# A recommender kernel on one core: linear products first in TensorE's tile, the rest between gram products, the MLP ahead of the third transposes, the four partial sums added on VectorE

### What does this kernel compute?

```python
B, F, V, E, D1, DD, L2 = (2048, 32, 6250, 64, 256, 16, 128)
emb = tables[jnp.arange(F)[None, :], sparse]
Lz = jnp.einsum('bfe,dfe->bd', emb, Wz) + bz
inner = jnp.einsum('bie,bje->bij', emb, emb)
Lp_inner = jnp.einsum('bij,dij->bd', inner, Wpi) + bpi
s = emb.sum(axis=1)
outer = s[:, :, None] * s[:, None, :]
Lp_outer = jnp.einsum('bij,dij->bd', outer, Wpo) + bpo
L1 = Lz + Lp_inner + Lp_outer + B1
deep_x = jnp.concatenate([L1, dense], axis=1)
h = jnp.tanh(deep_x @ W1 + b1)
h = jnp.tanh(h @ W2 + b2)
out = (h @ W3 + b3)[:, 0]
```

### What does the change do?

TensorE's step begins with half of the linear products (16 of 32), ahead of the sums; a quarter of them stands after the first two gram groups, the last quarter after the third. The transposes of the first quarter move behind the last gram group, those of the second into the middle of the outer contraction, and those of the third behind the third layer, just ahead of the fourth. A new VectorE reduction adds the four partial sums into `s_half`, so that the sums take 2 matmuls in place of 8. VectorE and ScalarE move all four gram groups first, and ScalarE spreads the third quarter after the last layer's output.

```diff
@@ -77,6 +77,7 @@
         xg = sb("xg", [P, 2, HB, F])
         gram = sb("gram", [P, JW, TB])
         s_part = sb("s_part", [P, NQ, HB])
+        s_half = sb("s_half", [P, HB])
         s_twice = sb("s_twice", [P, TB])
         rot_pairs = sb("rot_pairs", [P, 2, NR, TB])
         s_rot = rot_pairs[:, 0]
@@ -116,6 +117,7 @@
         lin_ready = sem("lin_ready")
         spread = sem("spread")
         part_ready = sem("part_ready")
+        half_ready = sem("half_ready")
         s_summed = sem("s_summed")
         gram_done = sem("gram_done")
         gram_lo_moved = sem("gram_lo_moved")
@@ -200,12 +202,11 @@
                 mm.then_inc(transposed, 1)
 
             def sum_halves(t):
-                pe.wait_ge(part_ready, quarter(t, NQ - 1))
+                pe.wait_ge(half_ready, t + 1)
                 pe.wait_ge(y_ready, t + 1)
-                for j in range(NQ):
-                    for h in range(2):
-                        mm = nc.tensor.matmul(ps_s[:, h * HB:(h + 1) * HB], stack_sb[:, h, :], s_part[:, j, :],
-                                              start=(j == 0 and h == 0), stop=(j == NQ - 1 and h == 1))
+                for h in range(2):
+                    mm = nc.tensor.matmul(ps_s[:, h * HB:(h + 1) * HB], stack_sb[:, h, :], s_half[:],
+                                          start=(h == 0), stop=(h == 1))
                 mm.then_inc(s_summed, 1)
 
             def grams(t, parity, g):
@@ -276,22 +277,23 @@
 
             def step(t, parity, use, last=False):
                 b, before = t - 1, 1 - parity
+                contract_linear(b, before, 0, LIN // 2)
                 sum_halves(b)
                 grams(b, before, 0)
                 grams(b, before, 1)
-                contract_linear(b, before, 0, LIN // 2)
+                contract_linear(b, before, LIN // 2, 3 * LIN // 4)
                 grams(b, before, 2)
+                contract_linear(b, before, 3 * LIN // 4, LIN)
+                grams(b, before, 3)
                 transposes(t, parity, use, 0)
-                contract_linear(b, before, LIN // 2, LIN)
-                grams(b, before, 3)
-                transposes(t, parity, use, 1)
                 contract_inner(b, 0, INN)
                 contract_outer(b, 0, OUT // 2)
-                transposes(t, parity, use, 2)
+                transposes(t, parity, use, 1)
                 contract_outer(b, OUT // 2, OUT)
                 layer1(b)
                 layer2(b)
                 layer3(b)
+                transposes(t, parity, use, 2)
                 if last:
                     contract_linear(t, parity, 0, LIN // NQ * (NQ - 1))
                 transposes(t, parity, use, 3)
@@ -377,10 +379,15 @@
 
             def quarter_sum(t, parity, j):
                 dve.wait_ge(spread, quarter(t, j))
-                if j == 0 and not (isinstance(t, int) and t == 0):
-                    dve.wait_ge(s_summed, t)
                 nc.vector.reduce_sum(s_part[:, j, :], xg[:, parity, :, j * CQ:(j + 1) * CQ],
                                      AX_X).then_inc(part_ready, 1)
+
+            def sum_quarters(t):
+                dve.wait_ge(part_ready, quarter(t, NQ - 1))
+                if not (isinstance(t, int) and t == 0):
+                    dve.wait_ge(s_summed, t)
+                nc.vector.reduce_sum(s_half[:], s_part[:].rearrange("p j b -> p b j"),
+                                     AX_X).then_inc(half_ready, 1)
 
             def gram_lo(t, g):
                 gram_moves_may_start(dve, t, g)
@@ -401,18 +408,17 @@
 
             def step(t, parity):
                 b = t - 1
-                gram_lo(b, 0)
-                gram_lo(b, 1)
-                gram_lo(b, 2)
+                sum_quarters(b)
+                for g in range(NQ):
+                    gram_lo(b, g)
                 quarter_in(t, parity, 0)
-                gram_lo(b, 3)
+                form_pairs(b)
                 quarter_sum(t, parity, 0)
-                form_pairs(b)
                 quarter_in(t, parity, 1)
                 quarter_sum(t, parity, 1)
+                bias_l1(b)
                 quarter_in(t, parity, 2)
                 quarter_sum(t, parity, 2)
-                bias_l1(b)
                 quarter_in(t, parity, 3)
                 quarter_sum(t, parity, 3)
 
@@ -432,6 +438,7 @@
             with dve.Fori(0, NT // 2 - 1) as u:
                 step(u * 2 + 2, 0)
                 step(u * 2 + 3, 1)
+            sum_quarters(NT - 1)
             for g in range(NQ):
                 gram_lo(NT - 1, g)
             form_pairs(NT - 1)
@@ -480,16 +487,14 @@
             def step(t, parity):
                 b = t - 1
                 sums_to_sbuf(b)
-                gram_hi(b, 0)
-                gram_hi(b, 1)
-                gram_hi(b, 2)
+                for g in range(NQ):
+                    gram_hi(b, g)
                 spread_quarter(t, parity, 0)
-                gram_hi(b, 3)
                 spread_quarter(t, parity, 1)
-                spread_quarter(t, parity, 2)
                 tanh1(b)
                 tanh2(b)
                 store_y(b)
+                spread_quarter(t, parity, 2)
                 spread_quarter(t, parity, 3)
 
             act.wait_ge(id_loaded, 2 * DMA_INC)
```

### What did one profiled run look like?

The page is one execution under the profiler, slowest core; times in us unless marked ns, Lnnn a source line. Parts: engine busy times, 40 slices in busy tenths (PEclk is TensorE's granted clock), DMA queues, the critical chain, the costliest instruction groups (busy, mean ns, idle before and its releaser), DMA issues.

```text
span 766.7 us, 11697 instructions
## 1 busy us (share of the span) xinstructions
PE 583.8 (76%) x4448; PEld 533.3 (70%) x4448; DVE 281.6 (37%) x723; ACT 331.9 (43%) x858; POOL 483.6 (63%) x516
## 2 busy tenths in 40 slices
PE   0118978686987868698786879878686987868967
PEld 0108878585877858588685859768585976868856
DVE  1135334162433426243341614425162433516150
ACT  0245345263534536353452634445264534536250
POOL 6777777777777777777777777777777675000000
PEclk9999869697796978989696987959697797978988
DMA  8636354363636336363643636354363635103030
GB/s 294 200 27 88 27 73 41 31 84 27 86 27 81 32 30 83 26 86 26 69 44 30 83 27 86 26 69 44 30 83 26 81 26 68 16 3 57 1 61 1
DMA packets 55209, 44.07 MB, mean 57 GB/s; under 512 B 9715, under 2 KB 46467, under 8 KB 54659
## 3 DMA queue, kind: packets, MB, share of 16 engines
q0 software_dynamic: 16384, 16.81, 26.4%
q1 hardware_dynamic: 38804, 26.99, 17.2%
HBM read 42.70 MB, written 1.06 MB: 57 GB/s over the span
## 4 chain that ended last, share of the span: by engine, by line
PE 56%; ACT 21%; DVE 12%; issue 6%; POOL 4%; DMA 1%; ACTq 0%; DVEq 0%; SPq 0%
ACT xg L451 14%; PE ps_l L238 10%; PE ps_g L221 9%; PE ps_l L229 9%; PE ps_l L249 9%; PE ps_mlp L207 7%; ACT gram L332 5%; DVE linT L376 4%; POOL emb L185 4%; DVE gram L332 4%; PE ps_t L198 3%; PE ps_mlp L260 3%; DVE s_part L382 3%; PE ps_mlp L267 2%; PE ps_mlp L257 2%
## 5 line engine op out<-in xcount | busy, mean ns | idle before, releaser
L185 POOL DMA_INDIRECT emb<-tables,row_of x512 | 483.4, 944 | 163.6 <-issue 155.1
L451 ACT COPY xg<-linT 64x256 f32<-64x256 f32 x256 | 161.8, 632 | 187.6 <-DVE linT L376 185.3
L332 DVE COPY gram<-ps_g 32x64 f32<-32x64 f32 x512 | 137.5, 268 | 165.3 <-PE ps_g L221 156.5
L332 ACT COPY gram<-ps_g 32x64 f32<-32x64 f32 x512 | 138.2, 270 | 66.9 <-PE ps_g L221 60.8
L249 PE MATMUL ps_l<-rot_pairs,wpo_sb 128*128 128x128 f32 (+1 forms) x1088 | 132.9, 278 | 0.0
L249 PEld LDWEIGHTS ps_l<-rot_pairs,wpo_sb 128*128 128x128 f32 (+1 forms) x1088 | 126.3, 192 | 4.0
L229 PE MATMUL ps_l<-linT,wz_sb 128*128 128x128 f32 x1024 | 127.8, 285 | 0.8 <-DVE linT L376 0.8
L229 PEld LDWEIGHTS ps_l<-linT,wz_sb 128*128 128x128 f32 x1024 | 123.3, 201 | 4.2 <-issue 2.9
L207 PE MATMUL ps_mlp<-s_part,stack_sb 128*128 128x64 f32 x256 | 57.0, 415 | 67.4 <-DVE s_part L382 57.9
L238 PE MATMUL ps_l<-gram,wpi_sb 128*128 128x128 f32 x512 | 79.4, 329 | 35.6 <-ACT gram L332 35.6
L376 DVE COPY linT<-ps_t 128x512 f32<-128x512 f32 x64 | 44.0, 688 | 166.5 <-PE ps_t L198 166.0
(11 more groups left out here) (28 smaller groups left out, 127.2 us busy)
## 6 DMA issues: line engine op xcount, KB each, us to landing
rot_pairs<-s_scratch SPq DMA_DIRECT2D x16, 544.0 KB
emb<-tables,row_of POOLq DMA_INDIRECT x512
rot_pairs<-s_scratch SPq DMA_DIRECT2D x16, 512.0 KB
wpo_sb<-wpo_a SPq DMA_DIRECT2D x1, 2176.0 KB, 17.5
rot_pairs<-wpo_b SPq DMA_DIRECT2D x1, 2176.0 KB, 23.4
wz_sb<-wz_t SPq DMA_DIRECT2D x1, 2048.0 KB, 9.6
wpi_sb<-wpi_t SPq DMA_DIRECT2D x1, 1024.0 KB, 12.2
s_scratch<-s_twice SPq DMA_DIRECT2D x16, 64.0 KB, 1.8
```

What stands on the lines that cost most here:

```text
L185: nc.gpsimd.indirect_dma_start(out=emb[:, parity, c, :], out_offset=None, in_=rows, in_offset=bass.IndirectOffsetOnAxis(ap=row_of[:, t * F ...
L332: last = copy(dst, src)
L451: last = nc.scalar.copy(xg[g * E:(g + 1) * E, parity, :, f0:f0 + KQ], src.rearrange("p k b -> p b k"))
```

### What were the times without the change?

| what | before |
|---|---|
| time, median of 3 (lowest to highest) | 770.45 us (766.96 to 771.33) |
| profiled execution: time / span | 768.49 us / 766.7 us |
| busy: PE / DVE / ACT / POOL | 583.8 (76%) / 281.6 (37%) / 331.9 (43%) / 483.6 us (63%) |
| PE waits for `s_part` at the sums (L207) | 57.9 us, 14 times |
| PE waits for `gram` at the inner contraction (L238) | 35.6 us, 16 times |
| copy of a transposed quarter (L376), VectorE | 64 times, mean 688 ns |
| spread of a quarter (L451), ScalarE | 256 copies, four to a quarter, mean 632 ns |
| chain that ended last, by engine | PE 56%, ACT 21%, DVE 12%, issue 6%, POOL 4% |

### Faster or slower?

Faster: a run takes 7.2% less time than it did.

The changed kernel takes 714.18 us (median of 4 runs, 713.73 to 714.36), the kernel before 769.57 us (4 runs): a ratio of 0.928, 95% interval 0.925 to 0.931. That is 55 us less; 25 us less were predicted, and the time lies under the range of 727 to 758 us.

What follows compares the result with a forecast made beforehand. TensorE is on most of a tile's 45.34 us chain, with gram moves pacing the shortened stretch. 7.0 us off the stretch less 4.8 at the end: 2.2, counted as 1.8 over 14 periods, 25 us; 745 us, range 727 to 758.

Steps and rivals of the forecast that it cites:

- a clock that stays up: Through grams and inner contraction, it could save more than the forecast; given as a reason for the range, 727 to 758 us.
- The stretch from sums to inner contraction: From a tile's sums to its inner contraction: 20.2 us before, inner contraction starting near 13.2 us after, so 7.0 us less.
- the sums' 3.67 us: At the sums on TensorE: 16 matmuls of 3.67 us become 4, about 0.9 us.
- The gram moves: Between sums and inner contraction: they set the pace, 2.3 us per group; TensorE delays the third and fourth by about 1 us.
- The discount: On the net per tile: 2.2 us counted as 1.8 us over 14 periods, since other tiles are a little shorter.
- The end: At the tile's end: third and fourth quarter pass one after the other, with the new reduction and handovers about 4.8 us more.
- the linear products fit into the wait: Ahead of the sums: the linear products at the front fit into the wait even at half speed, 7.7 us.
- The last tile: At the end of the run: the last tile gains nothing, while the first gains about 1 us.
- The strongest way to the other side: Sums to inner contraction: loses only 2.8 us, outweighed by 4.8 at the end; 798 us; chance of slower 0.06.

### Why was the prediction wrong?

The direction was right, and so were the work that moves and the end that it costs; the gain was twice the forecast. The main cause of the measured 55 us: in the mean of 14 tiles, from one tile's sums to the next, 5.63 us of work left the path between sums and inner contraction (half of the linear products went into the wait ahead of the sums, the sums shrank from 16 matmuls to 4, one quarter's transposes moved), TensorE's low clock cost 2.77 us less, and the tile's end grew by 4.60 us. With 0.07 us elsewhere that is 3.73 us net, 14 times. As the end takes back most of the work, the larger part of the gain is the clock.

The step that failed is the clock, which the sum put at nothing. It read every price from one tile, kept the inner contraction at that tile's 5.44 us, and named a clock that stays up only as a reason for its range, which gave it 18 us at most. Of the 1.93 us a tile that were missing (3.73 against 1.8), about 0.7 are the stretch from sums to inner contraction, 0.7 the way from inner to outer contraction, 0.4 a discount and 0.2 the end.

- **The stretch from sums to inner contraction.** The prediction took 7.0 us off it, paced by the gram moves. Measured in the mean of 14 tiles: 20.60 to 12.90 us, 7.70 off. The tile that it read had 20.20 us, 0.4 less than the mean, and it put the new stretch at 13.2 us, 0.3 too high. Two runs split the loss. With unread products that keep TensorE busy until the sums, the granted clock was 1.00 through the stretch, which then took 16.83 us in the old kernel and 11.20 us in the new one. So 5.63 us are work that is gone from it, and 2.07 us are clock, whose price in the stretch fell from 3.77 to 1.70 us. The 7.0 us held some 1.4 us of that without naming it, as they counted the sums' 3.67 us at 1.2 GHz as work (1.99 us at 2.4 GHz); that the term came near is in part luck. The gram moves alone did not set the pace: in one tile of the changed kernel VectorE stood idle for 1.42 us in all ahead of the third and fourth group, waiting for TensorE, where the prediction had about 1 us.
- **The clock at the inner contraction, the term that the sum lacked.** From inner to outer contraction the mean fell by 0.70 us, with the same work: about 5.27 us in 9 of the first 14 tiles before, in 2 after, and about 3.65 us in nearly all others (one of 5.18 us after is a wait for `pairs`, not the clock). The contraction itself fell from 4.86 to 4.04 us in the mean.
- **The discount.** From 2.2 us of one tile the forecast went down to 1.8, since other tiles have shorter periods before. That was the wrong way: the tile read had the longest period of the 14, 45.34 us, but the five tiles with 44.5 to 44.6 us and a fast inner contraction only have the low clock elsewhere, in a stretch of 20.9 to 21.1 us. Against the mean period after, 41.05 us, they lost 3.5 us too.
- **The end.** Third and fourth quarter pass one after the other: 4.8 us predicted, 4.60 measured (5.58 to 10.18 us). With the third quarter's transposes put back ahead of the layers the end was 6.43 us and the kernel took 690.6 us, and with VectorE's addition alone the end grew by 0.54 us, so the term is what it was said to be. That the linear products fit into the wait was right too.
- **The last tile.** It was to gain nothing; the step into it gained 7.5 us and its tail 1.4. The first sums came 6.3 us later, and the first period was 6.0 us shorter, which the 14 periods hold already.
- **The strongest way to the other side** (the moves, with fewer products over them, let the stretch lose only 2.8 us) did not come: the stretch lost 7.70 us, as the moves still overlap TensorE's later gram groups.

The parts by themselves: VectorE's addition alone gave 741.8 us and 1.82 us a tile, the new order alone 743.2 us and 1.87 us a tile; together they make the 3.73 us of the whole nearly up. The new order pays only by the products in the wait: with these 16 put back behind the gram products, and all the rest kept, the kernel took 776.4 us, more than before.

Without the clock the net would have been 5.63 - 4.60 = 1.03 us a tile, 14 us (an estimate from the stages); the clock's 2.07 + 0.70 = 2.77 us a tile are 39 us of the 52 that the 14 periods gave. Two runs bear this out: with unread products in the wait of both kernels the old one took 717.4 us and the new one 715.3, so the change was then worth 2 us, with the inner contraction at the low clock in 10 of 14 tiles of the new one and 7 of the old one. What the traces show of that clock: before, in the tile read, it was at 1.2 GHz (granted 0.50) from the last transposes, behind the layers with their waits, through the wait of 4.15 us and the sums to the first grams; with unread products in that wait it was back at 2.4 GHz (1.00) when the sums began. The Trainium skill, "TensorE: Matmul & The Clock Gate", section "Part 1: The HAM clock gate", says that "the default state is throttled, and activity releases the throttle"; the run with unread products agrees (1.00 at the sums instead of 0.50). The Trainium skill prices low-clock time, on the same page in section "Terms", by its length times the share of the clock that is lost. An estimate by that rule of the Trainium skill, from the mean granted clocks 0.840 and 0.889: 245 us at half speed before, 158 after, so 44 us, with the low clock in waits counted in; the stages gave 39.

Open: why the inner contraction runs at the full clock in most tiles after, behind a wait of 1.83 us, and at the low one in most tiles before, behind 2.17 us. The length of that wait alone does not decide it: with unread products ahead of the sums the changed kernel waited the same 1.83 us and the contraction took 5.44 us in 10 of 14 tiles, and before the change both 3.81 and 5.44 us came behind 2.17 us. What the new order of VectorE's and ScalarE's lists gives by itself was not run.

### What carries over to other kernels?

Where TensorE waited at a fixed place in every tile, two things were lost: the wait itself, in which other work could run, and the clock of the work behind it. Price both, from several tiles and not from one, with the granted clock of each stage. And a low clock that was chased from one place came back at the next wait: a stage that got faster has not yet made the kernel faster.

### What was not expected of the hardware?

- Twelve products per tile that no one reads, put into a wait of 4.15 us, made the kernel before 51 us faster (717.4 against 768.9 us): the sums went from 3.67 to 1.99 us, the first two gram groups from 3.72 to 2.06, with a granted clock of 1.00 instead of 0.50.
- The same products in the changed kernel won nothing (715.3 against 714.2 us): the stretch fell by 1.70 us, the way from inner to outer contraction rose by 1.23, as the granted clock was now 0.53 at the start of the inner contraction in the tile shown, and `pairs` came later than TensorE asked for it.
